# Cross-attention's end in a decoder kernel: pair 6 multiplied in parts, its additions spread out, the receptance product moved

## The edit

Pair 6's output product is split. Its first sequence is multiplied in pair 6, one head at a time into bank 7 (`project_out_head`), the first head before the scores and the second after pair 5's product; the second sequence stays in pair 7. VectorE adds the first head of the first sequence ahead of pair 7's first copy, and the second head with the first head of the second sequence ahead of pair 7's last copy; the last two operations stay behind it. The receptance product goes behind the last output product, ahead of fewer idle transposes (14 or 22 for 34, and 3 for 4 between the two turns of the mixture).

```diff
--- before.py
+++ after.py
@@ -358,6 +358,7 @@
         cT_ps, cT_even, cT_odd = semaphore("cT_ps"), semaphore("cT_even"), semaphore("cT_odd")
         o_ps, context_ready = semaphore("o_ps"), semaphore("context_ready")
         wo_ps, wo_added = semaphore("wo_ps"), semaphore("wo_added")
+        head_ps = semaphore("head_ps")
         r1_ps, e1_arg, e1_exp = semaphore("r1_ps"), semaphore("e1_arg"), semaphore("e1_exp")
         two_hot, pos_ps, disp_ready = semaphore("two_hot"), semaphore("pos_ps"), semaphore("disp_ready")
         comb_ready, combT_ps, combT_ready = semaphore("comb_ready"), semaphore("combT_ps"), semaphore("combT_ready")
@@ -1011,12 +1012,27 @@
                                              xwT[r, 3, j, :], start=True, stop=True)
                     last.then_inc(wo_ps, 1)
 
+                def project_out_head(j, seq, h, b):
+                    if h == 0:
+                        pe.wait_ge(context_ready, it * (PAIRS * GROUP) + j * GROUP + seq + 1)
+                    else:
+                        pe.wait_ge(head_ps, it + 1)
+                    r = slice(h * DK, (h + 1) * DK)
+                    for t in range(seq * QT, (seq + 1) * QT):
+                        o = (h * QT + t % QT) * D
+                        last = pe.matmul(ps[:, b, o:o + D], CTs[r, j % 2, t * P:(t + 1) * P],
+                                         xwT[r, 3, j, :], start=True, stop=True)
+                    last.then_inc(wo_ps if h else head_ps, 1)
+
                 def queries_read(j):
                     pe.wait_ge(q_ready, it * PAIRS + j + 1)
 
                 def beside_turns(j, t):
+                    if t == 3 and j == PAIRS - 2:
+                        queries_read(PAIRS - 1)
+                        project_out_head(j, 0, 0, 7)
                     if t == 2 and j == PAIRS - 1:
-                        project_out(j - 1, range(GROUP), 0)
+                        project_out(j - 1, [1], 0)
                     if t == 3 and j == PAIRS - 1:
                         project_out(j, [0], 2)
 
@@ -1040,9 +1056,8 @@
                         if j in (3, 4) and more_groups:
                             pe.wait_ge(kvr_ready, (it + 1) * 3 + j - 2)
                         project_q(it, j + 2, 7)
-                    if t == 3 and j == 6 and more_groups:
-                        queries_read(7)
-                        rec_project(it + 1, 2, 7)
+                    if t == 3 and j == PAIRS - 2:
+                        project_out_head(j, 0, 1, 7)
 
                 values_read(it, 2, 0)
                 for seq in range(GROUP):
@@ -1067,11 +1082,14 @@
                         if t % QT == QT - 1:
                             values(j, t // QT)
                 project_out(PAIRS - 1, [1], 4)
-                keep_awake(6, 34)
+                if more_groups:
+                    pe.wait_ge(wo_added, (it + 1) * (PAIRS - 1))
+                    rec_project(it + 1, 2, 7)
+                keep_awake(6, 14 if more_groups else 22)
 
 
             def mixture_top2(it, more=True):
-                turn_x(it, 5, between=4)
+                turn_x(it, 5, between=3)
                 keep_awake(6, 3)
                 for t in range(TT):
                     if t % QT == 0:
@@ -2152,8 +2170,17 @@
                                                         op0=ALU.mult, op1=ALU.add)
                     return last
 
+                def add_early(j, h, b):
+                    if h == 0:
+                        dve.wait_ge(wo_ps, it * (PAIRS + 2) + j + 1)
+                    for t in tiles_of(0):
+                        o = (h * QT + t % QT) * D
+                        dve.scalar_tensor_tensor(out=X1[:, t, :], in0=ps[:, b, o:o + D],
+                                                 scalar=cross_inv[:, j % 2, 2 * t + h:2 * t + h + 1], in1=X1[:, t, :],
+                                                 op0=ALU.mult, op1=ALU.add)
+
                 def add_pair(j, b):
-                    dve.wait_ge(wo_ps, it * (PAIRS + 1) + j + 1)
+                    dve.wait_ge(wo_ps, it * (PAIRS + 2) + j + 1)
                     add_products(j, 0, range(TT), b)
                     dve.drain()
                     add_products(j, 1, range(TT), b + 1).then_inc(wo_added, 1)
@@ -2183,6 +2210,9 @@
                         rec_value_sum(it + 1)
 
                 def pair(j):
+                    last_pair = j == PAIRS - 1
+                    if last_pair:
+                        add_early(j - 1, 0, 7)
                     turned(j, 0)
                     row_max_ahead(j, 0, 0)
                     turned(j, 1)
@@ -2192,12 +2222,19 @@
                     beside_values(j)
                     turned(j, 2)
                     row_max_ahead(j, 2, 0)
+                    if last_pair:
+                        add_early(j - 1, 1, 7)
+                        dve.wait_ge(wo_ps, it * (PAIRS + 2) + j + 1)
+                        add_products(j - 1, 0, tiles_of(1), 0)
                     turned(j, 3)
                     row_max_ahead(j, 2, 1)
                     for h in range(2):
                         row_max_ahead(j, 3, h)
-                    if j:
-                        add_pair(j - 1, 4 if j < PAIRS - 1 else 0)
+                    if last_pair:
+                        dve.drain()
+                        add_products(j - 1, 1, tiles_of(1), 1).then_inc(wo_added, 1)
+                    elif j:
+                        add_pair(j - 1, 4)
                     dve.wait_ge(c_exp, it * (NS * PAIRS) + (j + 1) * NS)
                     dve.reciprocal(cross_inv[:, j % 2, :], rsum[:, j % 2, :])
                     dve.drain()
@@ -2211,7 +2248,7 @@
 
 
                 def add_last(seq):
-                    dve.wait_ge(wo_ps, it * (PAIRS + 1) + PAIRS + seq)
+                    dve.wait_ge(wo_ps, it * (PAIRS + 2) + PAIRS + 1 + seq)
                     for h in range(2):
                         add_products(PAIRS - 1, h, tiles_of(seq), 2 + 2 * seq + h)
                         dve.drain()
```

## What the kernel has to compute

```python
def _L1_xattn_ref(input_Q, input_K, input_V, Wq, bq, Wk, bk, Wv, bv, Wo):   # H = 16 heads, DK = 64, 512 context rows
    Q, K, V = _proj(input_Q, Wq, bq), _proj(input_K, Wk, bk), _proj(input_V, Wv, bv)
    scores = jnp.einsum('bhqd,bhkd->bhqk', Q, K) / np.sqrt(DK).astype(np.float32)
    attn = jax.nn.softmax(scores, axis=-1)
    context = jnp.einsum('bhqk,bhkd->bhqd', attn, V)
    context = context.transpose(0, 2, 1, 3).reshape(input_Q.shape[0], -1, H * DK)
    return jnp.einsum('bse,de->bsd', context, Wo)
...
x = _layernorm(x + _L1_xattn_ref(x, ctx_1024, ctx_1024, ...), axis=-1)
...
r = jax.nn.sigmoid((h * att_mix_r + sx * (1.0 - att_mix_r)) @ att_wr)    # the receptance, of _L0_attn_ref
```

## The kernel as it stood

| | us |
|---|---|
| Median of three runs | 1144.55 |
| The profiled execution's own time | 1142.77 |
| Its span in the trace | 1140.7 |
| TensorE matmul busy | 1067.3 (94%) |
| TensorE weight load busy | 674.1 (59%) |
| VectorE busy | 723.4 (63%) |
| ScalarE busy | 645.7 (57%) |
| GpSimd busy | 166.9 (15%) |

### One profiled run, no edit

One profiled execution on the slowest core, in us unless ns is written; L12 is line 12 of the kernel. 1 busy time (PEld: TensorE's weight loads), 2 busy tenths in 40 slices (PEclk: granted clock), 3 DMA queues, 4 the chain that ended last, 5 costly groups with the idle time before them and its releaser, 6 DMA issues.

```text
span 1140.7 us, 23186 instructions
## 1 busy us (share of the span) xinstructions
PE 1067.3 (94%) x9137; PEld 674.1 (59%) x9137; DVE 723.4 (63%) x1837; ACT 645.7 (57%) x1432; POOL 166.9 (15%) x237
## 2 busy tenths in 40 slices
PE   8899999999999998999899999999999999999997
PEld 6563564556775456555686355555577636645566
DVE  6542676888653376788855248688875417678871
ACT  5560457775653165777566136677666505577724
POOL 3210400121020030021102022021212004000000
PEclk9999999999999999999999999999999999999999
DMA  8400000000000000000000000000000000000000
GB/s 253 128 1 1 1 2 11 1 20 1 1 11 1 1 1 2 10 20 2 2 2 10 0 1 2 11 2 20 2 1 10 1 1 1 2 1 2 1 2 10
DMA packets 21069, 15.76 MB, mean 14 GB/s; under 512 B 872, under 2 KB 18645, under 8 KB 20957
## 3 DMA queue, kind: packets, MB, share of 16 engines
q1 hardware_dynamic: 20932, 14.24, 4.2%
q10 hardware_dynamic: 24, 0.01, 0.0%
HBM read 13.18 MB, written 1.05 MB: 12 GB/s over the span
## 4 chain that ended last, share of the span: by engine, by line
PE 71%; DVE 10%; ACT 9%; issue 5%; DVEq 2%; SPq 1%; POOL 1%; POOLq 0%; DMA 0%; ACTq 0%
PE ps L769 10%; PE ps L1001 8%; PE ps L965 8%; PE ps L983 6%; PE ps L803 4%; PE ps L809 4%; PE ps L1010 3%; PE ps L1129 2%; PE ps L800 2%; PE ps L1138 2%; ACT arena L1440 2%; ACT arena L1203 2%; PE ps L903 2%; DVE nmax L2141 2%; PE ps L784 1%
## 5 line engine op out<-in xcount | busy, mean ns | idle before, releaser
L1203 ACT ACTIVATE arena<-ps 128x512 f32<-128x512 f32 (+6 forms) x300 | 162.7, 574 | 123.3 <-PE ps L983 56.8
L2141 DVE TENSOR_REDUCE nmax<-ps 128x1 f32<-128x512 f32 x256 | 164.0, 684 | 23.5 <-PE ps L965 22.9
L1440 ACT ACTIVATE arena<-ps,nmax 128x512 f32<-128x512 f32 x256 | 173.4, 684 | 8.1 <-DVE nmax L2141 4.8
L1612 POOL TENSOR_TENSOR rstd<-mv,neg_half 128x2 f32<-128x2 f32 x72 | 49.7, 692 | 706.2 <-DVE mv L1785 706.2
L2146 DVE COPY arena<-ps 128x512 f32<-128x512 f32 x128 | 88.2, 689 | 60.8 <-PE ps L983 60.8
L983 PEld LDWEIGHTS ps<-ident,arena 64*128 64x128 f32 x2048 | 76.4, 138 | 83.2 <-issue 42.6
L769 PE MATMUL ps<-big,w1a 128*128 128x512 f32 x256 | 118.4, 605 | 0.1
L983 PE MATMUL ps<-ident,arena 64*128 64x64 f32 x2048 | 92.2, 228 | 12.2 <-ACT arena L1203 6.2
L769 PEld LDWEIGHTS ps<-big,w1a 128*128 128x128 f32 x256 | 46.0, 189 | 55.9 <-issue 54.7
L2033 DVE TENSOR_TENSOR big<-XT,ps 128x512 f32<-128x512 f32 x32 | 22.0, 687 | 89.9 <-PE ps L754 89.6
L1366 ACT ACTIVATE big<-ps 128x512 f32<-128x512 f32 x16 | 9.6, 597 | 117.6 <-PE ps L769 117.6
(11 more groups left out here) (389 smaller groups left out, 1998.5 us busy)
## 6 DMA issues: line engine op xcount, KB each, us to landing
ctx<-in_ctx_dram SPq DMA_DIRECT2D x4, 512.0 KB, 4.2
w1a<-in_L_ffn_W_dram SPq DMA_DIRECT2D x1, 2048.0 KB, 9.4
w1b<-in_L_ffn_W_dram SPq DMA_DIRECT2D x1, 2048.0 KB, 11.7
w2b<-in_L_ffn_W_dram SPq DMA_DIRECT2D x8, 256.0 KB, 5.8
X<-in_x_dram SPq DMA_DIRECT2D x4, 256.0 KB, 2.9
out_dram<-Y SPq DMA_DIRECT2D x4, 256.0 KB, 2.3
arena<-in_L_xattn_Wq_dram SPq DMA_DIRECT2D x1, 512.0 KB
arena<-in_L_xattn_Wk_dram SPq DMA_DIRECT2D x1, 512.0 KB
```

Of the source, the lines that this page charges most:

```text
L1203: return act.activation(dst, src, ACT.Copy)
L1440: act.activation(cprob[:, 2 * (t % 2) + h, :], bank(2 * (t % 2) + h), ACT.Exp, bias=nmax[:, s:s + 1], accum_out=rsum[:, j % 2, s:s + 1]).t ...
L2141: dve.tensor_reduce(nmax[:, s:s + 1], bank(s % 4), AX.X, ALU.max, negate=True)\
```

## Measured

New time over old: 0.9968, so close to no change.

| | before | after |
|---|---|---|
| Median, us | 1144.5 (6 runs) | 1140.65 (6 runs, 1138.39 to 1143.47) |
| Ratio to before | 1 | 0.9968 (0.9955 to 0.9982) |
| The profiled execution, us | 1142.77 | 1142.79 |
| Its span, us | 1140.7 | 1140.8 |
| Granted TensorE clock of it | 0.998 | 0.993 |

The kernel is faster by 0.32%, 3.7 us by the ratio (0.0032 x 1144.5). Yet the two profiled executions have nearly the same span. The explanation starts there: the first product of the mixture's router marks the end of cross-attention in each group. The next two fences are timelines, of the kernel before and of the changed one: start, length, engine, line, operation.

A forecast was written before the change was run, and what follows sets the result against it. The bound was taken to be hand-overs between TensorE and VectorE at each cross-attention's end. VectorE 1.74 us sooner, the last copy 0.4 later, TensorE's product then deciding: 0.83 us a group, 3.3 in four, giving 1141.2 us (1139.9 to 1143.0, 8 in 10).

The forecast's parts named there:

- VectorE, 1.3 us late: End of each cross-attention: VectorE starts the last four additions at 1097.93, 1.29 us after TensorE's product is done at 1096.64.
- TensorE's product would take over as the limit: End of cross-attention: TensorE's last product decides, the last four additions begin at about 1097.1 instead of 1097.93, 0.83 us gained.
- The margin: Last four additions: six moved at 0.29 us each bring VectorE 1.74 us sooner, ready about 1096.6; TensorE's product ends about 1097.05.
- the receptance product could leave pair 6 without gain: Pair 6: taking the receptance product out brings nothing, since the next turn waits for VectorE's additions.
- two additions fit in the idle time ahead of pair 7's first copy: Before pair 7's first copy: two of the six moved additions take 0.64 us, where VectorE idles 0.74 us.
- the four additions would hold the last copy up by 0.4 us: Before pair 7's last copy: four additions take 1.25 us against 0.85 us idle, so it starts about 0.4 us later.
- the small products on TensorE would all fall in the wait at the end of pair 6: Pair 6: the small products on TensorE fall in the wait for VectorE's additions before the next turn; no cost was forecast.
- the thinner filling might let TensorE's clock fall: TensorE's idle transposes: thinner filling lowers its clock, one of two alternatives ending at 1145.5 us; no chance of its own given.

## Review

### Why the prediction was right, and which terms were off

The change made the kernel 0.32% faster (1144.5 to 1140.65 us, ratio 0.9968, 0.9955 to 0.9982; in a second measurement 0.9963). 1141.2 us was predicted, within 1139.9 to 1143.0. The main cause: VectorE adds six of pair 6's eight products ahead of pair 7's last copy instead of behind it, so that the last four additions of the group follow that copy after 3.96 us instead of 5.21. That is the additions' doing and nothing else's. With TensorE's new order kept and all eight additions behind the copy the distance was 5.22 us and a group took 0.12 us more than before; with two of the eight early it was 4.69 us and a group took 0.39 less; with six early a group takes 1.0 us less. (These are the last group's figures.)

Point by point, per group, in the last group of the trace:

| Stretch | predicted | before to after | measured |
|---|---|---|---|
| Pair 6's copy to pair 7's first turn | 0 | 6.37 to 6.50 us | +0.13 |
| First turn to the last copy | +0.4 | 7.27 to 7.37 us | +0.10 |
| Last copy to the last four additions | -1.23 | 5.21 to 3.96 us | -1.25 |
| Last additions to the router | 0 | 4.22 to 4.26 us | +0.04 |
| Sum | -0.83 | | -0.98 |

- That VectorE, 1.3 us late, was what the last four additions waited for, and that TensorE's product would take over as the limit: right. The additions now idle 0.21 us for it. The margin was set too wide: the forecast took 0.29 us off VectorE for each of six additions, 1.74 in all, and had it ready 0.5 us ahead of TensorE's product (1096.6 against 1097.1). VectorE came 1.46 us nearer (5.21 to 3.96, less the 0.21 of idle time), and the kernel with two early additions shows 0.26 each (5.22 to 4.69). That did not change the sum, since the product decides either way.
- That the receptance product could leave pair 6 without gain, since the next turn waits for VectorE there: right. With that move alone the kernel took 1144.74 us, ratio 1.0008 (0.9998 to 1.0018), and its second, third and last groups took 274.22, 274.35 and 270.79 us against 274.23, 274.31 and 270.76.
- That two additions fit in the idle time ahead of pair 7's first copy: right. They take 0.61 us, 0.64 was forecast, and the copy begins 0.75 us after the turn's start, against 0.74.
- That the four additions would hold the last copy up by 0.4 us: wrong in size. It was 0.10. The sum set their whole length, 1.25 us, against the 0.85 us in which VectorE was listed as idle. But here the starts decide, not the lengths: the two copies start 1.54 us apart, the first addition starts 0.60 after the copy's start (the copy is listed with 0.69), and from there four additions take 1.04 to the next start; 0.60 + 1.04 is 1.64, and 1.64 - 1.54 is the 0.10. The Trainium skill, page "VectorE: DVE Perf Modes", section "The DRAIN you can't avoid", calls the flush behind a VectorE operation a start-to-start gap, and notes that an operation that isn't held starts earlier. The trace agrees in this: the addition begins 0.09 us before the listed end of the copy (1092.99 against 1092.39 + 0.69).
- That the small products on TensorE would all fall in the wait at the end of pair 6: wrong, by 0.13 us a group. The product of the first head stands ahead of the next pair's scores, so the row maxima that read them end later, and behind them the additions of pair 5, which the next turn waits for. The kernel with TensorE's order alone has the same loss (6.49 against 6.37 us), and the one with only the receptance moved has none. That the place ahead of the scores does it is read from the rows (three maxima take 2.01 us in place of 1.88); it wasn't tried by moving that product.
- That the thinner filling might let TensorE's clock fall, named as a way to the other side: not in the changed kernel, but close by. In both of its profiled executions the clock is 1.00 from 65 to 1130 us, and TensorE idles 0.19 to 0.23 us ahead of the turn of the normed rows. Two kernels had the same thin filling and all eight additions late: the one with only the receptance product moved, and the one with TensorE's new order. There it idled 1.39 to 1.51 us, and in both the clock was 0.57 from 559 to 563 us. In the second it was 0.57 from 1105 to 1109 us too, and from the last mark to the end it took 39.63 us in place of 38.55. Over ten runs each the two had a median clock between 0.993 and 0.994, against 0.997 for the kernel before. So part of the time of the kernel with TensorE's new order (median 1146.04 us) is the clock's. That the idle time made the clock fall is not shown: no run changed the filling alone.

The two misses pull apart, +0.30 and -0.13; with +0.02 and -0.04 from the other two stretches they leave 0.98 against 0.83: four groups give 3.9 us where 3.3 was forecast, and 4.1 us was measured between two executions, one of each kernel, with the clock at 1.00 through the first 60 us (spans of 1140.7 and 1136.6).

### What to carry to other kernels

Where one engine is late for an operand that another has had ready, find what it does in between, and move that into idle time ahead of the hand-over before; the gain ends where the other engine becomes the limit, and that can be read from the trace in advance. Reckon whether work fits a gap from start to start, not from listed lengths against listed idle time. A product put "into a wait" is best placed behind whatever still feeds the engine that is being waited for; ahead of it, one cost 0.13 us a group here. Filling that is cut to fit a shorter stretch belongs with the change that shortens it: where the stretch stayed long, the clock fell in some groups.

### What was not expected of the hardware

The granted clock of TensorE in the opening can move the time by as much as the change does. In one execution of the changed kernel it was 0.89 in the first 60 us, a mix of the two levels (2.4 and 1.2 GHz); in another execution of the same kernel it was 1.00. The first reached the end of the first cross-attention at 286.01 us, the second at 281.90, and the spans were 1140.8 and 1136.6 us, while from there on the groups took the same time within 0.05 us. The kernel before has a like spread, 1142.63 to 1147.06 us over 27 runs; of the runs without a trace only the mean clock is known, not where it fell. In the slower of the two executions the clock was 1.00 in the first 5 us, 0.90 from 5 to 10 and 0.76 from 10 to 15, then 1.00, 0.66 from 25 to 30 and 0.67 from 50 to 60. TensorE had been busy for 3.11 us of the 5 before it first fell, and exactly as long in the kernel before, where the clock stayed at 1.00 through these 60 us: no run here shows what makes it fall in one execution and not in the next. The Trainium skill, page "TensorE: Matmul & The Clock Gate", section "What's actually happening", says that the gate passes either half or all of the clock's pulses, and that how much of a kernel's start runs slow varies between runs of one kernel. On the first point the trace agrees as far as it goes: the lowest window of five microseconds is 0.50 (55 to 60 us). On the second it agrees only in that executions of one kernel differ, here by 4.1 us; the start itself, the first 5 us, ran at 1.00 in both, and the falls came later. Between 65 and 1130 us the clock fell only in the two kernels with the thin filling and all additions late, and there not in every group.
